# Graph attention on eight cores: one broadcast transfer for a burst's weights, and new orders on all engines

**Profiler page.** One profiled execution on the slowest core, in us unless ns is written; L12 is line 12 of the kernel. 1 busy time (PEld: TensorE's weight loads), 2 busy tenths in 40 slices (PEclk: granted clock), 3 DMA queues, 4 the chain that ended last, 5 costly groups with the idle time before them and its releaser, 6 DMA issues.

```text
span 87.9 us, 2380 instructions; the slowest of 8 cores (86.0 to 87.9 us)
## 1 busy us (share of the span) xinstructions
PE 78.1 (89%) x732; PEld 66.6 (76%) x732; DVE 64.9 (74%) x293; ACT 63.5 (72%) x239; POOL 60.0 (68%) x77
## 2 busy tenths in 40 slices
PE   5970899999999999999999999999999999999400
PEld 5940687787899888977888699899998998978200
DVE  0043664961995999649899879999899999899740
ACT  5313843799799999999998897679769599217330
POOL 3000000999993999992998819993989989888840
PEclk9999999999999999999999999999999999999995
DMA  1979999995883103455633444300453212022324
GB/s 24 255 179 257 263 268 255 317 237 146 234 307 163 41 0 130 157 140 143 203 114 90 119 156 125 101 4 0 97 138 112 74 53 87 14 90 84 134 83 148
DMA packets 11297, 12.17 MB, mean 139 GB/s; under 512 B 1812, under 2 KB 8980, under 8 KB 11284
## 3 DMA queue, kind: packets, MB, share of 16 engines
q1 hardware_dynamic: 11284, 12.01, 46.8%
HBM read 9.04 MB, written 2.97 MB: 137 GB/s over the span
## 4 chain that ended last, share of the span: by engine, by line
POOL 37%; ACT 18%; PE 17%; issue 14%; DMA 7%; SPq 1%; POOLq 1%; DVE 1%; ACTq 0%
ACT probs L685 13%; POOL folded L335 9%; DMA neg_scores<-w_qk 7%; POOL xT_lo L367 6%; PE ps_proj L462 5%; POOL rstd L378 5%; POOL xb L325 4%; POOL folded L340 4%; PE ps_scores L511 3%; POOL w_lo L362 2%; POOL z L387 2%; ACT probsT L694 2%; POOL shift L382 2%; PE ps_proj L448 2%; POOL var_eps L373 2%
## 5 line engine op out<-in xcount | busy, mean ns | idle before, releaser
L685 ACT ACTIVATE probs<-neg_scores,neg_max 128x128 f32<-128x128 f32 x96 | 37.2, 395 | 1.6 <-DVE neg_max L830 1.6
L830 DVE CUSTOM_DVE_ANT_0 neg_scores<-ps_scores,adj_sb 128x128 f32<-128x128 f32 x96 | 21.2, 284 | 4.8 <-PE ps_scores L511 3.7
L685 ACT ACTIVATION_READ_ACCUMULATOR probs<-neg_scores,neg_max 128x1 f32 x96 | 18.7, 195 | 0.0
L448 PE MATMUL ps_proj<-w_hi,xT_hi 128*128 128x384 f32 x48 | 17.4, 363 | 0.0
L335 POOL TENSOR_TENSOR folded<-neg_scores 128x512 f32<-128x512 f32 x12 | 15.5, 1288 | 1.8 <-DVE neg_max L830 1.7
L450 PE MATMUL ps_proj<-w_lo,xT_hi 128*128 128x384 f32 x48 | 16.2, 337 | 0.0
L449 PE MATMUL ps_proj<-w_hi,xT_lo 128*128 128x384 f32 x48 | 16.1, 336 | 0.0
L694 ACT ACTIVATE probsT<-ps_probsT 128x512 f32<-128x512 f32 x19 | 11.2, 591 | 6.3 <-PE ps_probsT L523 6.2
L523 PE MATMUL ps_probsT<-ident,probs 128*128 128x128 f32 x76 | 11.7, 276 | 0.0
L350 POOL TENSOR_TENSOR w_lo<-folded,w_hi 128x768 fp32r<-128x768 f32 x1 | 1.9, 1851 | 13.6 <-ACT w_hi L662 13.6
L523 PEld LDWEIGHTS ps_probsT<-ident,probs 128*128 128x128 f32 x76 | 8.8, 140 | 2.2 <-issue 0.9
(11 more groups left out here) (79 smaller groups left out, 145.9 us busy)
## 6 DMA issues: line engine op xcount, KB each, us to landing
xb<-x_rows SPq DMA_DIRECT2D x2, 768.0 KB, 18.8
out<-z SPq DMA_DIRECT2D x8, 192.0 KB, 1.9
blocks_rest<-blocks SPq DMA_DIRECT2D x5, 256.0 KB, 2.3
probsT<-blocks_rest SPq DMA_DIRECT2D x20, 64.0 KB, 2.1
weightT<-weight_rest SPq DMA_DIRECT2D x20, 64.0 KB, 2.3
neg_scores<-x_turned SPq DMA_DIRECT2D x3, 256.0 KB, 4.9
neg_scores<-w_qk SPq DMA_DIRECT2D x6, 128.0 KB, 6.4
x_raw<-x_turned SPq DMA_DIRECT2D x1, 768.0 KB, 13.4
```

The source lines that it names most:

```text
L448: pe.matmul(dst, lhs_hi(c), rhs_hi(c), start=(c == 0), stop=False)
L685: ex = act.activation(of_head(probs[:, s % PROBS, :, :], s, j), scored, ACT.Exp, bias=neg_max[n][:, h:h + 1], scale=-1.0, accum_out=prob_s ...
L830: op = dve.tensor_tensor_reduce(neg_scores[n][:, h, :], ps_scores[j][:, i * N:(i + 1) * N], adj_sb[:, G, :], -2.0, NEG_INIT, ALU.add, ALU.min,
```

**Old kernel.**

- time, median of 2 runs: 90.03 us (89.89 to 90.16)
- the profiled execution: 89.65 us; span of its slowest core 87.9 us
- spans of the 8 cores: 86.0 to 87.9 us
- busy: TensorE, VectorE, ScalarE, GpSimd: 78.1, 64.9, 63.5, 60.0 us
- mean granted clock of the slowest core: 0.989

**Task.**

```python
scale = jnp.asarray(HIDDEN, x.dtype) ** (-0.5)
q = (x @ Wq.T).reshape(b, n, NUM_HEADS, HEAD)
k = (x @ Wk.T).reshape(b, n, NUM_HEADS, HEAD)
v = (x @ Wv.T + bv).reshape(b, n, NUM_HEADS, HEAD)
bias = (spatial_encoding + edge_encoding)[:, None]        # adj + adj
scores = jnp.einsum('bqhd,bkhd->bhqk', q, k) * scale + bias
row_nonzero = jnp.any(scores != 0, axis=-1, keepdims=True)
scores = jnp.where(row_nonzero, scores, -jnp.inf)
p = jnp.nan_to_num(softmax(scores, axis=-1))
out = jnp.einsum('bhqk,bkhd->bqhd', p, v).reshape(b, n, h)
y = x + out @ Wo.T + bo
m, s = jnp.mean(y, -1, keepdims=True), jnp.var(y, -1, keepdims=True)
return (y - m) / jnp.sqrt(s + 1e-5)
```

**Change tried.** The weights of a burst are written to DRAM with the heads in another order (head group first), so that each of the four groups reads 512 consecutive values, and one transfer brings back all four groups where four transfers did. The orders of calls of SyncE, GpSimd, TensorE, ScalarE and VectorE change; the calls themselves are the same.

```diff
             def spread_weights(b):
...
-                by_row = weight_rest[b].rearrange("(i j) a r -> j i (a r)", j=RG)
-                for j in range(RG):
-                    rows = weightT[b % 2][j * D:(j + 1) * D, :].rearrange("p (i q) -> p i q", i=BURST)
-                    sp.dma_start(rows, by_row[j:j + 1, 0:BURST, :].to_broadcast([D, BURST, N]))\
-                        .then_inc(weight_loaded[b % 2], DMA)
+                by_row = weight_rest[b, 0:SLOTS].rearrange("(j i c) a r -> j c (i a r)", j=RG, c=1)
+                sp.dma_start(weightT[b % 2][:, :], by_row.to_broadcast([RG, D, BURST * N]))\
+                    .then_inc(weight_loaded[b % 2], DMA)
...
             load_xb(1)
+            save_blocks(0)
             save_weights(0)
-            save_blocks(0)
+            spread_weights(0)
+            place_blocks(0)
+            save_weights(1)
             save_blocks(1)
-            place_blocks(0)
-            spread_weights(0)
+            save_blocks(2)
             place_blocks(1)
-            save_weights(1)
-            save_blocks(2)
-            save_blocks(3)
             place_blocks(2)
             spread_weights(1)
+            save_blocks(3)
...
             add_bo(6)
             normalise(2)
             normalise(3)
+            add_bo(7)
             normalise(4)
             normalise(5)
-            add_bo(7)
             normalise(6)
             normalise(7)
...
             project_k(0, 2)
+            project_v(0)
             turn_probs(1)
-            project_v(0)
+            project_v(1)
+            scores(2)
             turn_probs(2)
-            scores(2)
-            project_v(1)
+            project_q(1, 0)
             turn_probs(3)
             project_v(2)
-            project_q(1, 0)
+            project_k(1, 0)
             turn_probs(5)
-            project_k(1, 0)
+            project_v(3)
             turn_probs(7)
-            project_v(3)
             scores(3)
             project_k(1, 1)
             burst_times_v(0)
             turn_probs(9)
             project_k(1, 2)
-            turn_probs(11)
             project_q(1, 1)
             project_q(1, 2)
+            turn_probs(11)
             burst_times_v(1)
             scores(4)
             turn_probs(13)
             project_v(4)
             turn_probs(14)
+            burst_times_v(2)
+            turn_probs(15)
+            scores(5)
             project_v(5)
-            turn_probs(15)
-            burst_times_v(2)
-            scores(5)
-            turn_probs(16)
             project_v(6)
             project_out(0)
+            turn_probs(16)
+            project_v(7)
             turn_probs(17)
-            project_v(7)
+            project_out(1)
...
             project_out(5)
+            turn_last_weights(1)
             last_times_v(1)
-            turn_last_weights(1)
             project_out(6)
             project_out(7)
...
-                    dve.tensor_tensor(weight_pad[:, 0:SLOTS], nonzero[n][:, :], recip[:, :], ALU.mult).then_inc(padded, 1)
+
+                    pad = weight_pad[:, 0:SLOTS].rearrange("p (j i) -> p i j", j=RG)
+                    dve.tensor_tensor(pad, nonzero[n][:, :].rearrange("p (i j) -> p i j", j=RG),
+                                      recip[:, :].rearrange("p (i j) -> p i j", j=RG), ALU.mult).then_inc(padded, 1)
...
             keep_v(2)
-            head_weights(0)
-            turn_blocks(6)
             find_zero_rows(1)
-            add_bias(11)
             keep_k(1, 0)
             head_weights(1)
-            turn_blocks(8)
+            turn_blocks(6)
             add_bias(12)
             keep_v(3)
+            add_bias(13)
+            keep_k(1, 1)
+            find_zero_rows(2)
+            turn_blocks(8)
             turn_blocks(10)
-            keep_k(1, 1)
             weigh_heads(0)
```

More of the change, by code:

```diff
@@ L46, in graph_attention_layernorm @@
     cells += [(4, 1), (5, 1), (4, 2), (5, 2), (6, 1), (6, 2), (7, 1), (7, 2)]
-    stages = [("q", 0, 1), ("k", 0, 1), ("q", 0, 2), ("k", 0, 2), ("v", 0), ("v", 1), ("v", 2), ("q", 1, 0),
+    stages = [("q", 0, 1), ("k", 0, 1), ("q", 0, 2), ("k", 0, 2), ("v", 0), ("v", 1), ("q", 1, 0), ("v", 2),
               ("k", 1, 0), ("v", 3), ("k", 1, 1), ("k", 1, 2), ("q", 1, 1), ("q", 1, 2), ("v", 4), ("v", 5),
@@ L301, in _ @@
             spread_weights(2)
+            place_blocks(4)
             save_weights(3)
-            place_blocks(4)
             spread_weights(3)
             save_weights(4)
+            spread_weights(4)
             store(0)
-            spread_weights(4)
             store(1)
@@ L402, in _ @@
             split_x1(0)
-            fold_scores(1, 0)
             split_x1(1)
             split_x1(2)
+            fold_scores(1, 0)
             fold_scores(1, 1)
+            fold_scores(2, 0)
+            fold_scores(2, 1)
+            wo_low()
             add_bo(0)
             add_bo(1)
-            fold_scores(2, 0)
+            fold_scores(3, 0)
+            low_heads(0)
             add_bo(2)
[L411 to L414, removed]
             fold_scores(3, 1)
@@ L418, in _ @@
             fold_scores(4, 0)
+            add_bo(4)
+            low_heads(2)
             fold_scores(4, 1)
-            low_heads(2)
+            add_bo(5)
             fold_scores(5, 0)
-            add_bo(4)
             normalise(0)
-            add_bo(5)
             fold_scores(5, 1)
@@ L620, in _ @@
             turn_probs(14)
+            burst_times_v(2)
+            turn_probs(15)
+            scores(5)
             project_v(5)
-            turn_probs(15)
-            burst_times_v(2)
-            scores(5)
-            turn_probs(16)
             project_v(6)
             project_out(0)
+            turn_probs(16)
+            project_v(7)
             turn_probs(17)
-            project_v(7)
+            project_out(1)
             turn_probs(18)
-            project_out(1)
+            burst_times_v(3)
             turn_probs(19)
-            burst_times_v(3)
+            project_out(2)
             turn_probs(20)
-            project_out(2)
+            burst_times_v(4)
             turn_probs(21)
-            burst_times_v(4)
             project_out(3)
+            turn_probs(22)
             turn_last_weights(0)
-            turn_probs(22)
             last_times_v(0)
@@ L729, in _ @@
             w_high_part(1, 0)
+            keep_q(0, 0)
             w_high_part(1, 1)
-            keep_q(0, 0)
             w_high_part(1, 2)
@@ L736, in _ @@
             wv_high_parts()
+            copy_probs(0)
             exponentials(1)
-            copy_probs(0)
             x1_high_part(0)
             keep_q(0, 2)
+            x1_high_part(1)
             exponentials(2)
+            exponentials(3)
             copy_probs(1)
-            exponentials(3)
+            x1_high_part(2)
             exponentials(4)
-            x1_high_part(1)
             copy_probs(2)
-            x1_high_part(2)
             exponentials(5)
+            copy_probs(3)
+            keep_q(1, 0)
             exponentials(6)
-            copy_probs(3)
             exponentials(7)
             copy_probs(5)
-            keep_q(1, 0)
             exponentials(8)
+            wo_high_parts()
+            exponentials(9)
             copy_probs(7)
-            exponentials(9)
             exponentials(10)
-            wo_high_parts()
             exponentials(11)
+            exponentials(12)
+            keep_q(1, 1)
             copy_probs(9)
-            exponentials(12)
             exponentials(13)
-            exponentials(14)
-            keep_q(1, 1)
             keep_q(1, 2)
             copy_probs(11)
+            exponentials(14)
+            copy_probs(13)
             exponentials(15)
-            copy_probs(13)
+            copy_probs(14)
             exponentials(16)
-            copy_probs(14)
             copy_probs(15)
             exponentials(17)
+            exponentials(18)
             copy_probs(16)
-            exponentials(18)
             exponentials(19)
             copy_probs(17)
+            exponentials(20)
             copy_probs(18)
-            exponentials(20)
             copy_probs(19)
@@ L781, in _ @@
             copy_probs(20)
+            exponentials(22)
             copy_probs(21)
-            exponentials(22)
             exponentials(23)
+            copy_last_weights(0)
             copy_probs(22)
-            copy_last_weights(0)
             copy_probs(23)
@@ L882, in weigh_heads @@
                 weights = weightT[b % 2]
-                dve.wait_ge(weight_loaded[b % 2], RG * DMA * (b // 2 + 1))
+                dve.wait_ge(weight_loaded[b % 2], DMA * (b // 2 + 1))
                 dve.wait_ge(pv_done, BURST * (b + 1))
@@ L942, in _ @@
             add_bias(2)
+            add_bias(3)
             keep_k(0, 1)
-            add_bias(3)
             add_bias(4)
@@ L947, in _ @@
             add_bias(6)
+            keep_k(0, 2)
             add_bias(7)
-            keep_k(0, 2)
```

(34 more changed lines are left out.)

**Estimate beforehand.** The prediction took TensorE to bound the kernel where the change acts. From 90.0 us it took off 0.4 us in the tail and added 0.2 us for small-tile groups: 89.8 us, range 89.1 to 90.9 us.

**Outcome.** Run time went up by 12.2%.

The kernel became slower: 101.35 us (median of all executions; 100.18 to 104.94) against 89.99 us. Some executions, the profiled one of 102.0 us among them, take longer with a lower clock on one die, and the ratios of this document leave them out: 100.7 us on average against 89.8 us, a ratio of 1.122 with a 95% interval of 1.116 to 1.127.

The account below looks back on a forecast made before the run.

Parts of the forecast that it names:

- The weights come earlier, and no time hangs on them: Weights' return from DRAM: one issue instead of four of about 0.43 us, so earlier; only VectorE waited, 0.9 us; counted nothing.
- A transfer is worth only its own wait: Weights' return: the one wait for them is 0.9 us of VectorE, TensorE did not stand still for it; counted nothing.
- A TensorE that never waits before cannot lose much: From 12.5 to 80 us: TensorE busy every microsecond; its only waits for other engines, 3.1 and 1.0 us, come earlier.
- The orders move work that had slack: From 12.5 to 80 us: new orders only move work of engines already ahead of TensorE, whose matmul count stays.
- A few more small-tile groups behind transposes cost 0.2 us: TensorE's new order: more scores and probabilities-times-v groups directly behind transposes, 0.1 to 0.2 us a step; perhaps 0.2 us lost.
- The strongest way to be slower was ScalarE stalled by late block transposes: From 20 to 50 us: later block transposes stall ScalarE, then TensorE, by 2.3 us, giving 92.1 us; over 2% slower: 0.11.
- The tail gives back 0.4 us: After TensorE's end: GpSimd adds bo to graph 7 earlier, so the last rstd starts near 84.0 instead of 84.41 us.

**Why the prediction was wrong.**

The prediction was 89.8 us, and the kernel took 101.35 us. The main cause: the single transfer reads a source whose outermost dimension is 4, and ran on 4 of the core's 16 DMA engines. Its share of them was 0.25, where one of the four old transfers had 0.76, and the weights came 6.7 us after the issue. With the bytes kept, and the outermost dimension at 2, 4, 8 and 32 (two, one, one and four transfers), the kernel with the new orders took 110.9, 100.7, 95.7 and 93.1 us, which is 1.22, 1.12, 1.07 and 1.03 times the kernel before.

- **The weights come earlier, and no time hangs on them: wrong, and the step that failed.** The prediction took one issue instead of four for a saving, and counted nothing since TensorE had not stood still for the weights. It looked at the number of issues and not at the shape of the transfer. VectorE's wait for the weights went from 0.9 to 12.8 us (10.4 us on a core of the other die). With the old orders the single transfer alone made the kernel 6% slower, 95.8 against 90.7 us.
- **A transfer is worth only its own wait: wrong.** The prediction weighed the transfer by VectorE's wait for it alone. In the changed kernel the slow transfer also delayed what was issued right behind it. Saves of blocks that nobody changed landed in 5.0 us instead of 2.3, and the next save of weights took 4.0 us on the chain. So TensorE stalled 5.2 us for blocks, which is not a wait for weights. It takes both parts of the change: with the single transfer and the old orders the saves landed in 2.3 us and TensorE waited 0.4 us at most for blocks, and with four transfers and the new orders they landed in 2.2 us and TensorE waited 2.6 us, since it came to the product earlier.
- **A TensorE that never waits before cannot lose much: wrong.** Windows without idle time (from 12.5 to 80 us in the kernel before) say that the other engines kept ahead, not by how much. One bank holds a burst's product until VectorE has weighed it, so weights that VectorE waits 2.4 to 4.7 us for are late for the next product (TensorE waited 2.6 us for the weighing), and GpSimd's split waited 13.8 us for VectorE instead of 2.3.
- **The orders move work that had slack: wrong by some 2.6%.** With four transfers back and the new orders kept, the ratio was 1.026 (1.016 to 1.037); with the old orders and everything else the same it was 0.996 (0.993 to 0.9996). One wait that came with the orders is at a product with v that TensorE reached 1.7 to 3.6 us before its blocks were back. Putting that call later took this wait away, and a wait for GpSimd of 0.5 to 1.7 us appeared instead. Whether time came off is not settled: the two runs that a ratio should rest on took 91.1 and 91.9 us, some 1.4% above the kernel before, but the ratio on record is 1.032 (1.021 to 1.042). So which order costs how much is open. The two causes together cost more than their product (1.057 times 1.026 is 1.084, measured 1.122): in the changed kernel the product stands earlier and its blocks come later.
- **A few more small-tile groups behind transposes cost 0.2 us: not shown.** No run isolates this term.
- **The strongest way to be slower was ScalarE stalled by late block transposes: wrong mechanism.** It was given 92.1 us; ScalarE's wait for those transposes was 0.9 us in the kernel after.
- **The tail gives back 0.4 us: right by the trace, and of no use.** In the run with four transfers and the new orders the last residual no longer waits for GpSimd. The tail of it, VectorE's lines:

```profile
86.00 0.56 DVE L913 TENSOR_TENSOR z<-ps_proj,xb 128x384 f32<-128x384 f32 x1
86.59 0.56 DVE L919 BATCH_NORM_STATS2 bn<-z 128x6 f32<-128x384 f32 x1
87.19 0.18 DVE L923 BATCH_NORM_AGGREGATE mean_var<-bn 128x2 f32<-128x6 f32 x1
88.37 0.48 DVE L928 TENSOR_SCALAR z<-z,mean_var,rstd 128x384 f32<-128x384 f32 x1 [1.00 <-POOL rstd L377]
```

The last normalisation of the kernel before:

```profile
84.99 0.48 DVE L926 TENSOR_SCALAR z<-z,mean_var,rstd 128x384 f32<-128x384 f32 x1 [0.94 <-POOL rstd L378]
```

The last residual stands 2.37 us before the last normalisation (88.37 - 86.00), as it did before (84.99 - 82.68 = 2.31), but it now starts at the end of TensorE's last matmul (85.96) instead of 0.45 us after it (82.68 against 82.23). So the tail is some 0.4 us shorter, in a kernel that is still 2.6% slower.

**What to carry to other kernels.**

Before merging transfers, look at the outermost dimension of the merged one's source. Here a transfer with 2, 4 or 8 there had a share of 0.13, 0.25 or 0.51 of the 16 DMA engines, and four transfers with an outermost 32 beat one with 4 (93.1 against 100.7 us). The DMA share in a short window while only that transfer moves shows it at once (0.25 is four engines of 16). And a full TensorE is no proof of slack behind it: ask, for each transfer that gets slower, which later transfers queue behind it and which bank it keeps from being emptied.

**What the runs showed of the hardware.**

A stall can cost TensorE more than its length. With the four transfers put back and the new orders kept, windows around the stall of 2.6 us show a granted clock (PEclk) of half speed, 1.2 instead of 2.4 GHz, for some 3 us after it:

```profile
core 6: us, PE busy (x) PEld busy (x) DVE busy (x) ACT busy (x) POOL busy (x), PEclk, DMA share, GB/s
53.00:55.70 2.70, 0.16 (x2) 0.00 (x1) 2.70 (x25) 2.35 (x11) 2.62 (x4) 1.00 0.69 136
55.70:57.00 1.30, 1.27 (x25) 1.30 (x29) 1.27 (x3) 0.00 (x0) 1.30 (x2) 0.52 0.60 132
57.00:59.00 2.00, 2.00 (x23) 1.28 (x16) 1.57 (x3) 0.25 (x1) 0.32 (x1) 0.50 0.35 92
59.00:61.00 2.00, 2.00 (x38) 1.88 (x35) 0.82 (x8) 2.00 (x10) 1.85 (x2) 0.96 0.03 6
```

TensorE's timeline there shows the price. The product with v after the stall takes 1.93 us where the one before it took 1.08, and the transposes 1.12 instead of 0.60 to 0.66:

```profile
48.39 1.08 PE L529 MATMUL ps_o<-probsT,v_sb 128*32 128x128 f32 x32
...
52.56 0.60 PE L522 MATMUL ps_probsT<-ident,probs 128*128 128x128 f32 x4
55.73 1.93 PE L529 MATMUL ps_o<-probsT,v_sb 128*32 128x128 f32 x32 [2.57 <-DMA probsT<-blocks_rest]
57.59 1.12 PE L522 MATMUL ps_probsT<-ident,probs 128*128 128x128 f32 x4
```

It does not follow every such stall: in the same execution the clock fell on five of the eight cores around that time, and core 2, which stalled 3.5 us, kept the full clock (its product took 1.08 us). Where it falls, the time can go up by more than the sum of TensorE's waits; how much of the changed kernel's loss is due to this was not separated.
